# Loads in two halves with at most two of them outstanding, in a grouped-convolution block on 8 cores

## The chip, the cores and the metric

The kernel runs on the 8 cores of one Trainium2 chip, each with its own engines and on-chip memory, and with 16 DMA engines that move data between its memory and HBM. Every core does the same work on its own 4 of the 32 images. The time is in device microseconds of the slowest core.

## The reference

What is computed, for `x` of 32 x 56 x 56 x 512 floats, is one bottleneck block of a grouped convolution network with G = 8 groups and B = 128 inner channels:

```python
h = group_conv1x1(x, w1, b1)                 # 512 -> 128 channels, 8 groups
h = relu(bn(h, bn1))
h = channel_shuffle(h, G)
h = bn(depthwise3x3(h, dw_w, dw_b), bn2)     # 'SAME', 9 taps per channel
h = bn(h, bn3)
h = bn(group_conv1x1(h, w2, b2), bn4)        # 128 -> 512 channels
return relu(x + h)
```

`bn` is `gamma * (x - mean) * rsqrt(var + 0.001) + beta` with given statistics.

## The kernel before

Channels lie on the 128 partitions. A core's 4 images are cut into 18 chunks of rows: 14 rows each (1568 KB of `x`), but 7 rows (784 KB) for the first two and the last two. Image 0 is chunks 0 to 4, image 1 chunks 5 to 8, image 2 chunks 9 to 12, image 3 chunks 13 to 17. The 512 channels of a pixel are KC = 4 blocks of 128, and in a chunk the four blocks lie one behind the other, so that half a chunk is two blocks of channels. `x_sb` holds all of the core's input, so no load ever waits for a buffer; only the last chunk's place serves for constants first, until `w2_ready`.

For a chunk c, TensorE (PE) makes the first convolution (`conv1`, L465), which needs all four blocks of the chunk; ScalarE (ACT) writes `r_sb` from it (L311) and, on some chunks, the centre tap into `s_sb` (L322); VectorE (DVE) adds the other eight taps (`early` and `late`, four each, L408). Then for each block k, ACT seeds a PSUM bank with `x` and the bias (L332), PE adds the second convolution to it (`conv2`, L478), and ACT writes the result over `x` in `x_sb` (L338). DVE does this last step for chunk 17 (L444). The order on PE and ACT is the list `TURNS`, which the change leaves as it is.

All transfers are issued by SyncE (SP) in one program order: the constants, all 18 loads, then all stores. Load c waits until load c - 3 has landed (`OUTSTANDING`), store c until the results are there and, after the first four, until store c - 3 has landed; the first four stores wait for loads 14 to 17. Chunks 9 to 14 are stored in two halves, the others whole. A transfer is cut over the 16 DMA engines, and its semaphore reaches 16 when all of them have landed their part.

Of the kernel before, what the change touches and what calls it, by code (L numbers as in the profile page):

```python
# [16 lines left out]
KC = C // P  # L17
# [19 lines left out]
N_CHUNKS = len(CHUNKS)  # L37

PAIRS = 4
SEEDS_AHEAD = 2  # L40
OUTSTANDING = 3

LEADS = [9, 5, 4, 3, 3, 4, 4, 4, 5, 4, 4, 5, 4, 4, 4, 4, 4, 4]
R_BEFORE = [1, 3]
# [4 lines left out]
LATE_TAPS = [(-1, 1), (1, 0), (1, -1), (1, 1)]  # L49
N_EARLY, N_LATE = len(EARLY_TAPS), len(LATE_TAPS)  # L50


TAP0 = 0
DW_B, G2, B2, M2, G3, B3, M3, C1_B, G1, B1, M1 = range(9, 20)
# [8 lines left out]
def pixels(c):  # L63

    return (CHUNKS[c][2] - CHUNKS[c][1]) * W


def first_pixel(c):
    return CHUNKS[c][0] * H * W + CHUNKS[c][1] * W


def place(c):
    return KC * first_pixel(c)
# [52 lines left out]
def build(nc, x, consts, out):  # L126
    ctx = ExitStack()
    with ctx:
# [3 lines left out]
        def sem(name):  # L132
            return ctx.enter_context(nc.semaphore(name))
# [21 lines left out]

        ps = ctx.enter_context(nc.psum_tensor("ps", [P, 8, C], FP32))

        loaded = [sem(f"loaded{c}") for c in range(N_CHUNKS)]
        stored = [sem(f"stored{c}") for c in range(N_CHUNKS)]
        consts_in = sem("consts_in")  # L160
        filled = sem("filled")
# [22 lines left out]
        def dram(buf, c, lo=0, hi=KC):  # L184

            whole = buf[first_pixel(c) * C:(first_pixel(c) + pixels(c)) * C].rearrange("(p f) -> p f", p=P)
            return whole[:, lo * pixels(c):hi * pixels(c)]

        def on_chip(c, lo=0, hi=KC):
            return x_sb[:, place(c) + lo * pixels(c):place(c) + hi * pixels(c)]  # L190
# [22 lines left out]
        def s_rows(lo, hi):  # L213
            return s_sb[:, lo * W:hi * W]

        def tap_column(dr, dc):
            k = TAP0 + 3 * (dr + 1) + dc + 1
            return par[:, k:k + 1]

        @block.sync  # L220
        def _(sp):
            def load(c):
                sp.dma_start(on_chip(c), dram(x, c)).then_inc(loaded[c], 16)  # L223

            def store(c):
                for lo, hi in store_parts(c):
                    if c == N_CHUNKS - 1:
                        sp.wait_ge(last_out_ready, hi)
                    else:
                        sp.wait_ge(out_ready, c * KC + hi)  # L230
                    sp.dma_start(dram(out, c, lo, hi), on_chip(c, lo, hi)).then_inc(stored[c], 16)

            sp.dma_start(const_sb[:, :], consts).then_inc(consts_in, 16)  # L233
            for c in range(N_CHUNKS):
                if c >= OUTSTANDING:
                    sp.wait_ge(loaded[c - OUTSTANDING], 16)
                if c == N_CHUNKS - 1:
                    sp.wait_ge(w2_ready, 1)
                load(c)
            for c in range(N_CHUNKS):  # L240
                if c <= OUTSTANDING:
                    sp.wait_ge(loaded[N_CHUNKS - 1 - OUTSTANDING + c], 16)
                else:
                    sp.wait_ge(stored[c - OUTSTANDING], 16 * len(store_parts(c - OUTSTANDING)))
                store(c)
            for c in range(N_CHUNKS):
                sp.wait_ge(stored[c], 16 * len(store_parts(c)))
# [47 lines left out]
        @block.scalar  # L295
        def _(act):
            act.wait_ge(sqrt_in, 1)
            nc.scalar.activation(sq_out[:, :], sq_in[:, :], ACT.Sqrt).then_inc(sqrt_done, 1)  # L298

            def copy_w2(t):  # L300
                act.wait_ge(w2_scaled, 1)
                nc.scalar.copy(w2_sb[:, :], ps[:, 2 * (t % PAIRS)]).then_inc(w2_ready, 1)  # L302

            def relu_r(t, c):
                image, lo, hi = CHUNKS[c]
                if c == 0:
                    act.wait_ge(bn1_ready, 1)
                if image:
                    act.wait_ge(tapped_late, late_taps_below(c))
                act.wait_ge(c1_done, c + 1)  # L310
                nc.scalar.activation(by_bank(r_rows(lo, hi)), pair(t), ACT.Relu, bias=bias1,  # L311
                                     scale=scale1).then_inc(r_ready, 1)

            def centre(c):
                image, lo, hi = CHUNKS[c]
                if c == CENTRES_BY_ACT[0]:
                    act.wait_ge(taps_ready, 1)
                    act.wait_ge(beta_ready, 1)
                if image:
                    act.wait_ge(c2_done, KC * (rows_used_by(c)[-1] + 1))  # L320
                act.wait_ge(r_ready, c + 1)
                nc.scalar.activation(s_rows(lo, hi), r_rows(lo, hi), ACT.Identity, bias=beta,  # L322
                                     scale=tap_column(0, 0)).then_inc(centred_act, 1)

            def seed(t, u):
                c, k = u // KC, u % KC
                if u == 0:
                    act.wait_ge(bias4_ready, 1)
                    act.wait_ge(banks_open, 2 * PAIRS)
                wait_for_pair(act, t)  # L330
                act.wait_ge(loaded[c], 16)
                nc.scalar.activation(pair(t), by_bank(on_chip(c, k, k + 1)), ACT.Identity,  # L332
                                     bias=bias4[:, k:k + 1]).then_inc(seeded, 1)

            def relu_x(t, u):
                c, k = u // KC, u % KC
                act.wait_ge(c2_done, u + 1)
                nc.scalar.activation(by_bank(on_chip(c, k, k + 1)), pair(t), ACT.Relu).then_inc(out_ready, 1)  # L338

            for t, (kind, n) in enumerate(TURNS):  # L340
                ahead = TURNS[t + SEEDS_AHEAD] if t + SEEDS_AHEAD < len(TURNS) else ("", 0)
                if ahead[0] == "x":
                    seed(t + SEEDS_AHEAD, ahead[1])
                if kind == "r":
                    relu_r(t, n)
                elif kind == "x" and n < (N_CHUNKS - 1) * KC:
                    relu_x(t, n)
                elif kind == "w2":
                    copy_w2(t)
                for c in CENTRES_BY_ACT:  # L350
                    if t == centre_turn(c):
                        centre(c)
# [94 lines left out]
        @block.tensor  # L447
        def _(pe):
            def scale_w2(t):

                pe.wait_ge(tables, 3 + 2 * KC)
                wait_for_pair(pe, t)
                for k in range(KC):
                    pe.wait_ge(diagonal_ready, k + 1)
                    last = nc.tensor.matmul(ps[:, 2 * (t % PAIRS), k * P:(k + 1) * P], w2_wide[:, k * P:(k + 1) * P],  # L455
                                            diagonal[:, k], start=(k == 0), stop=True, skip_group_check=True)
                last.then_inc(w2_scaled, 1)

            def conv1(t, c):
                pe.wait_ge(loaded[c], 16)  # L460
                wait_for_pair(pe, t)
                for h in range(pixels(c) // HALF):
                    for k in range(KC):
                        at = place(c) + k * pixels(c) + h * HALF
                        last = nc.tensor.matmul(bank(t, h)[2 * MID * k:2 * MID * (k + 1)], w1_sb[:, k],  # L465
                                                x_sb[:, at:at + HALF], start=True, stop=True)
                last.then_inc(c1_done, 1)

            def conv2(t, u):
                c, k = u // KC, u % KC  # L470
                if u == 0:
                    pe.wait_ge(w2_ready, 1)
                if k == 0:
                    pe.wait_ge(tapped_late, N_LATE * (c + 1))
                pe.wait_ge(seeded, u + 1)
                for h in range(pixels(c) // HALF):
                    top = CHUNKS[c][1] + h * HALF_ROWS
                    last = nc.tensor.matmul(bank(t, h), w2_sb[:, k * P:(k + 1) * P], s_rows(top, top + HALF_ROWS),  # L478
                                            start=False, stop=True, skip_group_check=True)
                last.then_inc(c2_done, 1)  # L480


            pe.wait_ge(filled, 1)
            for b in range(2 * PAIRS):
                nc.tensor.matmul(ps[:, b], zeros[0:1, 0:P], zeros[:, :], start=True, stop=True).then_inc(banks_open, 1)  # L485
            pe.wait_ge(consts_in, 16)
            for t, (kind, n) in enumerate(TURNS):
                if kind == "r":
                    conv1(t, n)
                elif kind == "x":  # L490
                    conv2(t, n)
                else:
                    scale_w2(t)
# [52 lines left out]
```

## Time and profile before

| | |
|---|---|
| median of 3 runs | 157.75 us (157.63 to 159.01) |
| profiled execution | 157.69 us |
| span on the slowest core (6) | 156.0 us |
| spans of the 8 cores | 154.0 to 156.0 us |
| DMA queue, share of 16 engines | 96.8% |
| PE, DVE, ACT busy | 82%, 85%, 82% |

The page shows one execution on the slowest core. Times within it count from the span's start. Busy shares are averages over the whole span; the stretches in which transfers or arithmetic hold the kernel are read from the views by time.

### The profile page before, as it was taken

How to read it: one execution, taken by the hardware profiler on the slowest of the kernel's cores; microseconds unless marked ns; L12 is line 12 of the kernel's file. 1: busy time of each engine (PE TensorE's matmuls, PEld its weight loads, DVE VectorE, ACT ScalarE, POOL GpSimd, SP SyncE). 2: the span in 40 equal slices, each digit the busy share in tenths (PEclk: the TensorE clock that was granted, in tenths of full speed). 3: DMA queues.
4: the chain of work that ended last, by engine and by line, in shares of the span. 5: the costliest groups of instructions: out<-in, count | busy, mean ns of one | idle time of the engine just before them, and what ended most of it. 6: DMA issues, size and time to landing. Idle time of an engine off the chain costs nothing.

```text
span 156.0 us, 1703 instructions; the slowest of 8 cores (154.0 to 156.0 us)
## 1 busy us (share of the span) xinstructions
PE 127.4 (82%) x528; PEld 53.9 (35%) x528; DVE 132.1 (85%) x172; ACT 127.2 (82%) x172; POOL 8.1 (5%) x30
## 2 busy tenths in 40 slices
PE   6251977988999999999999998999995959799400
PEld 2000342333434433344434433444352525453100
DVE  0639579999999999999999999999999999994400
ACT  3015188999999999999999999999998989999100
POOL 4286000000000000000000000000000000000000
PEclk9999999999999999999999999999999999999975
DMA  3999999999999999999999999999999999999992
GB/s 73 251 318 315 344 318 335 354 345 333 338 343 318 357 367 336 325 322 347 336 391 421 351 345 357 357 351 338 353 339 344 345 347 350 346 351 357 360 343 111
DMA packets 6200, 51.60 MB, mean 331 GB/s; under 512 B 688, under 2 KB 816, under 8 KB 3376
## 3 DMA queue, kind: packets, MB, share of 16 engines
q1 hardware_dynamic: 6192, 51.50, 96.8%
q8 instruction: 4, 0.07, 0.2%
q14 instruction: 4, 0.03, 0.1%
HBM read 25.81 MB, written 25.69 MB: 330 GB/s over the span
## 4 chain that ended last, share of the span: by engine, by line
DVE 58%; issue 16%; DMA 9%; PE 6%; ACT 4%; SPq 1%; DVEq 0%
DVE s_sb L408 55%; DMA x_sb<-x 9%; PE ps L478 4%; DVE s_sb L396 2%; PE ps L465 2%; ACT x_sb L338 1%; ACT ps L332 1%; ACT s_sb L322 1%; ACT r_sb L311 1%; SPq L223 1%; DVE x_sb L444 0%; SPq L233 0%; DVEq L415 0%
## 5 line engine op out<-in xcount | busy, mean ns | idle before, releaser
L408 DVE SCALAR_TENSOR_TENSOR s_sb<-r_sb,const_sb,s_sb 128x770 f32<-128x770 f32 (+7 forms) x144 | 123.3, 921 | 4.3 <-ACT r_sb L311 2.1
L478 PE MATMUL ps<-s_sb,w_sb 128*128 128x392 f32 x256 | 96.2, 511 | 8.6 <-DVE s_sb L408 4.9
L478 PEld LDWEIGHTS ps<-s_sb,w_sb 128*128 128x128 f32 x256 | 44.5, 189 | 60.4 <-ACT ps L332 21.3
L332 ACT ACTIVATE ps<-x_sb,work_sb 128x784 f32<-128x784 f32 (+1 forms) x72 | 64.9, 903 | 0.3 <-POOL work_sb L293 0.3
L338 ACT ACTIVATE x_sb<-ps 128x784 f32<-128x784 f32 (+1 forms) x68 | 53.8, 820 | 2.0 <-PE ps L478 1.8
L465 PE MATMUL ps<-x_sb,const_sb 128*32 128x392 f32 x256 | 27.5, 544 | 8.5 <-DMA x_sb<-x 8.5
L311 ACT ACTIVATE r_sb<-ps,work_sb 128x784 f32<-128x784 f32 (+1 forms) x18 | 17.6, 980 | 12.6 <-PE ps L465 12.5
L465 PEld LDWEIGHTS ps<-x_sb,const_sb 128*32 128x32 f32 x256 | 6.8, 114 | 26.6 <-issue 17.5
L322 ACT ACTIVATE s_sb<-r_sb,work_sb,const_sb 128x784 f32<-128x784 f32 (+1 forms) x11 | 11.4, 1038 | 0.1
L396 DVE TENSOR_SCALAR s_sb<-r_sb,const_sb,work_sb 128x784 f32<-128x784 f32 (+1 forms) x7 | 4.4, 626 | 3.3 <-ACT r_sb L311 3.3
L485 PE MATMUL ps<-s_sb 1*128 1x512 bf16 x8 | 3.6, 623 | 1.4 <-POOL s_sb L262 1.4
L444 DVE TENSOR_SCALAR x_sb<-ps 128x392 f32<-128x392 f32 x4 | 2.3, 567 | 2.6 <-PE ps L478 2.5
L368 DVE TENSOR_SCALAR sq_in<-const_sb 128x7 f32<-128x7 f32 x1 | 0.2, 172 | 3.7 <-DMA const_sb<-consts 3.7
L290 POOL TENSOR_SCALAR x_sb<-x_sb,work_sb 128x128 f32<-128x128 f32 x4 | 2.9, 738 | 0.1
L455 PEld LDWEIGHTS ps<-x_sb 128*128 128x128 f32 x8 | 1.7, 317 | 1.3 <-issue 1.3
L485 PEld LDWEIGHTS ps<-s_sb 1*128 1x128 bf16 x8 | 1.0, 133 | 3.1 <-issue 1.7
L298 ACT ACT_TABLE_LOAD x1 | 1.3, 1283 | 0.8 <-PEq L532 0.8
L455 PE MATMUL ps<-x_sb 128*128 128x128 f32 x8 | 1.9, 412 | 0.0
L287 POOL COPY x_sb<-const_sb 64x16 f32<-64x16 f32 x8 | 1.8, 222 | 0.5
L298 ACT ACTIVATE sq_out<-sq_in 128x7 f32<-128x7 f32 x1 | 0.2, 208 | 1.8 <-DVE sq_in L368 1.8
L302 ACT COPY w_sb<-ps 128x512 f32<-128x512 f32 x1 | 0.6, 566 | 0.0
L262 POOL MEMSET s_sb<- 1x512 bf16 x1 | 0.5, 516 | 0.3 <-POOLq L532 0.3
(29 smaller groups left out, 6.1 us busy)
## 6 DMA issues: line engine op xcount, KB each, us to landing
x_sb<-x SPq DMA_DIRECT2D x14, 1568.0 KB, 14.3
out<-x_sb SPq DMA_DIRECT2D x16, 784.0 KB, 11.2
out<-x_sb SPq DMA_DIRECT2D x8, 1568.0 KB, 13.7
x_sb<-x SPq DMA_DIRECT2D x4, 784.0 KB, 9.0
const_sb<-consts SPq DMA_DIRECT2D x1, 117.5 KB, 2.9
```

The costliest lines, as they stand in the source:

```text
L290: nc.gpsimd.tensor_scalar(diagonal[:, k], ident, scale4[:, k:k + 1], None, ALU.mult)\
L311: nc.scalar.activation(by_bank(r_rows(lo, hi)), pair(t), ACT.Relu, bias=bias1, scale=scale1).then_inc(r_ready, 1)
L322: nc.scalar.activation(s_rows(lo, hi), r_rows(lo, hi), ACT.Identity, bias=beta, scale=tap_column(0, 0)).then_inc(centred_act, 1)
L332: nc.scalar.activation(pair(t), by_bank(on_chip(c, k, k + 1)), ACT.Identity, bias=bias4[:, k:k + 1]).then_inc(seeded, 1)
L338: nc.scalar.activation(by_bank(on_chip(c, k, k + 1)), pair(t), ACT.Relu).then_inc(out_ready, 1)
L396: nc.vector.tensor_scalar(s_rows(lo, hi), r_rows(lo, hi), tap_column(0, 0), beta, ALU.mult, ALU.add).then_inc(centred_dve, 1)
L408: nc.vector.scalar_tensor_tensor(dst, rows(r_rows(lo + dr, hi + dr), dc), tap_column(dr, dc), dst, ALU.mult, ALU.add).then_inc(done, 1)
L444: nc.vector.tensor_scalar(by_bank(on_chip(N_CHUNKS - 1, k, k + 1)), pair(TURNS.index(("x", u))), 0.0, None, ALU.max).then_inc(last_out_rea ...
L455: last = nc.tensor.matmul(ps[:, 2 * (t % PAIRS), k * P:(k + 1) * P], w2_wide[:, k * P:(k + 1) * P], diagonal[:, k], start=(k == 0), stop=T ...
L465: last = nc.tensor.matmul(bank(t, h)[2 * MID * k:2 * MID * (k + 1)], w1_sb[:, k], x_sb[:, at:at + HALF], start=True, stop=True)
L478: last = nc.tensor.matmul(bank(t, h), w2_sb[:, k * P:(k + 1) * P], s_rows(top, top + HALF_ROWS), start=False, stop=True, skip_group_check= ...
L485: nc.tensor.matmul(ps[:, b], zeros[0:1, 0:P], zeros[:, :], start=True, stop=True).then_inc(banks_open, 1)
```

## The change

Chunks 0 to 4 are loaded as before. From chunk 5 on, each load is cut into two, blocks 0 and 1 and blocks 2 and 3 of the channels, so there are 31 load pieces instead of 18: 784 KB each for chunks 5 to 15, 392 KB each for chunks 16 and 17. Each piece has its semaphore. SP issues piece n, from piece 6 on, when piece n - 2 has landed on all engines; pieces 3 to 5 wait for the one three places back as before. Everything that waited for a chunk (ACT's seed, PE's first convolution) waits for both of its pieces. The first four stores wait for pieces 27 to 30.

```diff
+WHOLE_LOADS = 5
+LOAD_PARTS_OUT = 2
...
+LOADS = ([(c, 0, KC) for c in range(WHOLE_LOADS)]
+         + [(c, lo, lo + KC // 2) for c in range(WHOLE_LOADS, N_CHUNKS) for lo in (0, KC // 2)])
...
-        loaded = [sem(f"loaded{c}") for c in range(N_CHUNKS)]
+        loaded = [sem(f"loaded{n}") for n in range(len(LOADS))]
...
+        def wait_for_load(eng, c):
+
+            for n, (chunk, lo, hi) in enumerate(LOADS):
+                if chunk == c:
+                    eng.wait_ge(loaded[n], 16)
...
-            def load(c):
-                sp.dma_start(on_chip(c), dram(x, c)).then_inc(loaded[c], 16)
+            def load(n):
+                c, lo, hi = LOADS[n]
+                sp.dma_start(on_chip(c, lo, hi), dram(x, c, lo, hi)).then_inc(loaded[n], 16)
...
-            for c in range(N_CHUNKS):
-                if c >= OUTSTANDING:
-                    sp.wait_ge(loaded[c - OUTSTANDING], 16)
-                if c == N_CHUNKS - 1:
+            for n in range(len(LOADS)):
+                if n > WHOLE_LOADS:
+                    sp.wait_ge(loaded[n - LOAD_PARTS_OUT], 16)
+                elif n >= OUTSTANDING:
+                    sp.wait_ge(loaded[n - OUTSTANDING], 16)
+                if LOADS[n][0] == N_CHUNKS - 1:
                     sp.wait_ge(w2_ready, 1)
-                load(c)
+                load(n)
             for c in range(N_CHUNKS):
                 if c <= OUTSTANDING:
-                    sp.wait_ge(loaded[N_CHUNKS - 1 - OUTSTANDING + c], 16)
+                    sp.wait_ge(loaded[len(LOADS) - 1 - OUTSTANDING + c], 16)
...
-                act.wait_ge(loaded[c], 16)
+                wait_for_load(act, c)
...
-                pe.wait_ge(loaded[c], 16)
+                wait_for_load(pe, c)
```

On SP, the first loads before (columns per partition in each row; `loadedN` is the semaphore of load N, that is of chunk N):

```order
L223 DMA x_sb<-x 128x1568 x2
L223 DMA x_sb<-x 128x3136
L223 DMA x_sb<-x 128x3136 [waits loaded0]
L223 DMA x_sb<-x 128x3136 [waits loaded1]
L223 DMA x_sb<-x 128x3136 [waits loaded2]
L223 DMA x_sb<-x 128x3136 [waits loaded3]
L223 DMA x_sb<-x 128x3136 [waits loaded4]
```

The same place in the changed kernel, where `loadedN` is the semaphore of piece N:

```order
L235 DMA x_sb<-x 128x3136
L235 DMA x_sb<-x 128x3136 [waits loaded0]
L235 DMA x_sb<-x 128x3136 [waits loaded1]
L235 DMA x_sb<-x 128x1568 [waits loaded2]
L235 DMA x_sb<-x 128x1568 [waits loaded4]
L235 DMA x_sb<-x 128x1568 [waits loaded5]
L235 DMA x_sb<-x 128x1568 [waits loaded6]
```

Where three chunks were in the queue, there are two halves from piece 6 on, which waits for the whole chunk 4.

On SP, the end of the loads and the first stores before:

```order
L223 DMA x_sb<-x 128x3136 [waits loaded12]
L223 DMA x_sb<-x 128x1568 [waits loaded13]
L223 DMA x_sb<-x 128x1568 [waits w2_ready,loaded14]
L231 DMA out<-x_sb 128x1568 [waits out_ready,loaded14]
L231 DMA out<-x_sb 128x1568 [waits out_ready,loaded15]
L231 DMA out<-x_sb 128x3136 [waits out_ready,loaded16]
L231 DMA out<-x_sb 128x3136 [waits out_ready,loaded17]
```

And in the changed kernel:

```order
L235 DMA x_sb<-x 128x1568 [waits loaded24]
L235 DMA x_sb<-x 128x784 [waits loaded25]
L235 DMA x_sb<-x 128x784 [waits loaded26]
L235 DMA x_sb<-x 128x784 [waits w2_ready,loaded27]
L235 DMA x_sb<-x 128x784 [waits w2_ready,loaded28]
L243 DMA out<-x_sb 128x1568 [waits out_ready,loaded27]
L243 DMA out<-x_sb 128x1568 [waits out_ready,loaded28]
L243 DMA out<-x_sb 128x3136 [waits out_ready,loaded29]
L243 DMA out<-x_sb 128x3136 [waits out_ready,loaded30]
```

The last four load pieces are quarters of a full chunk, and the first two stores follow the last of them with nothing left to wait for.

## Rows read from the trace of the kernel before

**Rows 1.** The page, its head, and DMA over the span in 40 slices.

```profile
span 156.0 us, 1703 instructions; the slowest of 8 cores (154.0 to 156.0 us)
...
DMA  3999999999999999999999999999999999999992
GB/s 73 251 318 315 344 318 335 354 345 333 338 343 318 357 367 336 325 322 347 336 391 421 351 345 357 357 351 338 353 339 344 345 347 350 346 351 357 360 343 111
DMA packets 6200, 51.60 MB, mean 331 GB/s; under 512 B 688, under 2 KB 816, under 8 KB 3376
...
HBM read 25.81 MB, written 25.69 MB: 330 GB/s over the span
```

**Rows 2.** Busy time by stretch (us from the span's start), core 6; DMA share and GB/s last.

```profile
core 6: us, PE busy (x) PEld busy (x) DVE busy (x) ACT busy (x) POOL busy (x), PEclk, DMA share, GB/s
...
26.00:74.00 48.00, 45.43 (x218) 18.57 (x218) 47.65 (x52) 47.55 (x64) 0.00 (x0) 1.00 1.00 339
74.00:86.00 12.00, 11.93 (x46) 5.41 (x45) 11.86 (x14) 12.00 (x16) 0.00 (x0) 1.00 1.00 382
86.00:120.00 34.00, 31.25 (x128) 13.64 (x127) 33.61 (x38) 33.95 (x44) 0.00 (x0) 1.00 1.01 349
120.00:147.00 27.00, 22.96 (x70) 10.89 (x68) 23.49 (x34) 23.37 (x35) 0.00 (x0) 1.00 1.02 350
```

**Rows 3.** The page, the chain that ended last, by engine.

```profile
DVE 58%; issue 16%; DMA 9%; PE 6%; ACT 4%; SPq 1%; DVEq 0%
```

**Rows 4.** The same chain in order of time: start us, us, what.

```profile
34.06 0.03 DVE s_sb L408
...
41.67 0.04 DVE s_sb L408
...
48.99 0.03 DVE s_sb L408
...
145.92 0.57 DVE x_sb L444
```

**Rows 5.** SP's issues, 147 to 156 us: start us, us, what.

```profile
147.51 0.33 SPq L231 DMA_DIRECT2D out<-x_sb  x1
```

**Rows 6.** Who waited for whom on SP: us in total, times, longest.

```profile
SPq L223 <- DMA x_sb<-x: 65.8, 15, 5.6
SPq L231 <- DMA out<-x_sb: 42.0, 12, 4.2
```

**Rows 7.** The line of the loads, ns min/median/max of one issue.

```profile
L223 SPq DMA_DIRECT2D x_sb<-x x18: 328/328/432, 1.2 to 73.3; - x18
```

**Rows 8.** Instructions in order of time, 35.9 to 36.3 us; in brackets the idle before.

```profile
36.07 0.33 SPq L223 DMA_DIRECT2D x_sb<-x  x1
...
36.09 0.54 PE L465 MATMUL ps<-x_sb,const_sb 128*32 128x392 f32 x4 [0.63 <-DMA x_sb<-x]
```

**Rows 9.** ACT in order of time, 36.5 to 40 us.

```profile
38.26 1.02 ACT L311 ACTIVATE r_sb<-ps,work_sb 128x784 f32<-128x784 f32 x1
```

**Rows 10.** SP's first issue, 0 to 2 us.

```profile
0.80 0.38 SPq L233 DMA_DIRECT2D const_sb<-consts  x1
```

**Rows 11.** DMA busy tenths in 40 slices of 0.1 us, 0 to 4 us.

```profile
DMA  0000000000000000014995961090990943321399
```

**Rows 12.** The page, DMA issues: count, KB each, median us to landing.

```profile
x_sb<-x SPq DMA_DIRECT2D x14, 1568.0 KB, 14.3
...
const_sb<-consts SPq DMA_DIRECT2D x1, 117.5 KB, 2.9
```

**Rows 13.** DMA from 80 to 85 us.

```profile
DMA packets 359, 2.15 MB, mean 429 GB/s; under 512 B 41, under 2 KB 41, under 8 KB 335
```

**Rows 14.** DMA busy tenths in 40 slices of 0.15 us, 150 to 156 us.

```profile
DMA  9598959989989699787652431211101100000000
```

**Rows 15.** SP's issues, 77 to 82.5 us; the last of the three ends the stretch.

```profile
77.72 4.92 SPq L231 DMA_DIRECT2D out<-x_sb  x3
```

## Prediction

> **What bounds the kernel now.** I read the page's view by slices first. Its DMA row is at nine tenths from the second slice to the last but one, and the GB/s row stays between 315 and 421 from the third slice to the last but one [rows 1]. So the 16 DMA engines never run out of work: 51.6 MB pass in 156.0 us [rows 1], and the table of stretches shows how fast: 339 GB/s while only loads run (26 to 74 us), 382 GB/s in the 12 us where loads hand over to stores, 349 and 350 GB/s while only stores run [rows 2]. The sum of the transfers sets the end: 25.8 MB in, then 25.7 MB out [rows 1], one stream behind the other, because SyncE issues every load before the first store.
>
> The chain of waits names VectorE instead (58% of the span, L408) [rows 3], and that is the other half of the picture: DVE works 47.65 of the 48 us from 26 to 74 [rows 2], and the chain's last piece is DVE's at 145.92, 0.57 us long [rows 4]. The last store is issued at 147.51 [rows 5] and the span ends at 156.0. Its 784 KB are 2.37 us of traffic at 339 GB/s, so of the 8 us and more behind its issue most is the queue in front of it. The end therefore moves one for one with the transfers, later without limit, and earlier by some 4 us (156.0 - 147.51 = 8.5, less 2.37 and a turnaround of 1.0 to 2.5, worked out below) before the arithmetic would hold it.
>
> SyncE itself only waits: 65.8 us in 15 waits for loads, 4.4 us each, and 42.0 us for stores [rows 6]. Issuing is 0.33 us a load [rows 7].
>
> **What the change costs, part by part.** The profiled execution took 157.69 us (span 156.0 and 1.7 us around it), 0.06 us under the median of the three runs, 157.75; the sum is made against 157.69. One per cent, about what a measurement of this kernel can tell from no change, is 1.58 us.
>
> *Thirteen more DMAs and the second wait of PE and ACT.* 13 x 0.33 us on SP lie inside the 65.8 us in which it waits for loads anyway. PE and ACT now wait for two semaphores where one stood; both are set by the time the second half lands. Only for chunk 6 is PE at the landing: SP issues on a landing at 36.07 and L465 starts at 36.09 [rows 8]. Its r is written by ACT from 38.26 to 39.3 [rows 9]. DVE has 4 + 5 x 8 = 44 taps ahead of the first that reads it (a late tap of chunk 5); its steps of eight follow each other at 34.06, 41.67 and 48.99 in the chain [rows 4], the last of these being that tap. So a landing may be 9.7 us later before DVE waits. Zero for both. Without that cover it would be the delay itself, 1 us.
>
> *The shallower queue, steady part.* The gated loads are 24 halves' worth of 803 KB, 19.27 MB, 56.8 us at 339 GB/s [rows 2]. When half n-2 has landed on its last engine, half n-1 is still ahead of that engine: 803 KB / 339 GB/s = 2.37 us of cover. The turnaround (semaphore, SP, issue, first packet) must be shorter. No row shows it under load. From below: the constants are issued at 0.80 [rows 10] and their first packets move in the tenth of a us that begins at 1.7, 0.9 to 1.0 us later [rows 11]. From above: they have landed everywhere 2.9 us after issue [rows 12], less 120 KB / 339 GB/s = 0.35, so 2.5 us. At the lower end the last engine never runs dry; at the upper it loses 0.13 us per half, 24 x 0.13 = 3.1 us. Engines that are ahead run dry sooner, but the others can use that: in 80 to 85 us the same 16 engines move 429 GB/s [rows 13], so 339 needs 79% of them. I take 0, as the upper end contains the spread of 16 engines which the cover does not have to pay, and keep 0 to 3.1.
>
> *The quarter-sized pieces.* Chunks 16 and 17 have 7 rows, so their halves are 401 KB, with 1.18 us of cover. Three issues (pieces 28, 29, 30) have only such a piece ahead: 3 x (0 to 1.3) us, 0 to 3.9. I take 0.2. After piece 30 two stores follow at once and the queue is deep again.
>
> *The lead of the fast engines.* The engines end apart: in the last 6 us the DMA row begins to fall at 152.4 and reaches nothing at 154.8 [rows 14], so the first is 2.4 us ahead of the last, and adding up the tenths (50 tenths of 0.15 us = 0.75 us) the mean engine 1.6 us. Today nothing makes a fast engine wait, since the queue is 14.3 us deep from issue to landing [rows 12]. With the gate an engine can be ahead by cover minus turnaround, 0 to 1.4 us, before it idles; a mean lead of 0.7 us or less is left. The mean engine thus gives up 0.9 to 1.6 us once. If the lead grows back during 73 us of stores, the last engine pays that at the end; if it doesn't, nobody does. 0 to 1.6; I take 0.7.
>
> *The handover.* From 74 to 86 us 382 GB/s move against 344, the mean of before and behind: 0.46 MB, worth 1.3 us. That is the time in which some engines store while others still load. With a shorter lead the overlap is shorter: 0 to 1.3 us lost. I take 0.4.
>
> Half-sized pieces by themselves cost nothing in these rows: stores of 784 KB (120 to 147) run at 350 GB/s and those of 1568 KB (86 to 120) at 349 [rows 2]. The Trainium skill, "DMA: Bandwidth & Descriptors", section Rules for kernel authors, asks for at least 1 MiB per DMA for full bandwidth, which speaks against this change. By the trace it does not hold for pieces behind a queue; by its section on the anatomy of a DMA, 2.0 us fixed plus bytes at 436 GB/s, an estimate for one half alone is 3.8 us, and 24 halves strictly one after another would add 35 us. Two are in flight, so only its direction counts, and that is the second rival below.
>
> Sum: 157.69 + 0 + 0.2 + 0.7 + 0.4 = 158.99, so **159.0 us**, 0.8% over the median.
>
> **The rivals.** *The forecast*: the gate mostly holds the rate and costs 0 to 2.6 us (157.7 to 160.3). The change without any effect is its lower end: if turnaround and lead together stay under 2.37 us, the queue never shows a gap.
>
> *The gate starves the engines* (slower). Place: every half from chunk 5 on. It decides as soon as the turnaround passes 2.37 us less what the last engine's lag adds to it. Price: up to 3.1 us for the halves and 3.9 us for the quarters, over the 1.1 us of lead and handover: 157.69 + 8.1 = 165.8 at most; half of the unknown gives 162.3. For it: 2.9 us from issue to landing for a mere 117.5 KB [rows 12]. Against it: that was an empty queue at the program's start, and a fast engine's idle time can go to a slower one.
>
> *Aligned engines read better* (faster). Loads run at 339 GB/s and stores at 349 on the same engines; if holding all engines within one or two halves of the same region brings the reads to the stores' rate, 19.27 MB take 55.2 instead of 56.8 us: -1.6 us, 156.1. If the shorter lead also lasts to the end, up to 0.9 us more, 155.2. Against it: in the first slices, where the engines have had no time to drift apart, reads run at 318 and 315, below the later ones [rows 1].
>
> **How the numbers follow.** Forecast 0.55, starving 0.23, faster reads 0.22. Of the forecast 0.38 lies within 1% (up to 159.3) and 0.17 above; starving is all slower; of the faster reads 0.18 are beyond 1% and 0.04 within. So faster 0.18, same 0.42, slower 0.40. The range goes from 155.8, which leaves out the combined best case, to 163.0, which leaves out the upper part of the starving: 0.05 and 0.08 outside by my weights, the rest for what I have not thought of. Faster and slower both hold weight; the likeliest case by itself is 157.7 to 160.3.
>
> **What the next profile would show.** The forecast: DMA share in 26 to 74 us at 0.95 or more and GB/s 325 to 340; SP's waits for loads more in number and half as long; the first store issued a few us before the last load lands, with the last load landing about 1 us later than now, when the third of the stores from 77.72 on, which waits for it, is issued at 82.3 [rows 15]; DVE's chain unchanged, its last instruction at about 146; the peak above 400 GB/s at the handover lower or shorter. Starving would show as DMA share near 0.9 and GB/s under 320 in that stretch. Faster reads would show as 345 or more. The forecast is wrong if the end moves though the first store starts as before, or if DVE begins to wait.

## The result, and the profile after

The changed kernel takes 178.75 us (median of 4 runs, 176.33 to 179.93) where the kernel before takes 158.14: 20.6 us more, outside the range that was given. Two of the four runs (179.08 and 179.93 us) count as slow ones and are left out of the ratio, which is 1.118 with a 95% interval of 1.111 to 1.125. The two profiled executions, from which the readings below are taken, are 20.7 us apart (178.41 and 157.69).

The page of the changed kernel (head, DMA, the chain by engine, issues) against [rows 1, 3, 12]:

```profile
span 176.7 us, 1717 instructions; the slowest of 8 cores (171.3 to 176.7 us)
...
DMA  4999987888876966887885899999999999999995
GB/s 87 278 324 335 324 310 222 265 219 253 314 200 231 296 197 205 288 276 234 260 275 192 194 376 369 351 352 347 358 348 349 339 352 355 355 354 356 351 347 246
...
ACT 41%; PE 18%; issue 14%; DMA 8%; SPq 1%; DVE 0%; ACTq 0%
...
x_sb<-x SPq DMA_DIRECT2D x24, 784.0 KB, 6.5
```

The GB/s row tells it alone: from the seventh slice (26 us) to the twenty-third (102 us) it lies between 192 and 314, where it was 318 and more, and then it stands at 339 to 376 as before, up to the last slice. The loads are slow, the stores are not. The stretches of [rows 2]:

```profile
26.00:74.00 48.00, 42.41 (x213) 18.37 (x212) 47.65 (x52) 46.04 (x62) 0.00 (x0) 1.00 0.78 244
74.00:86.00 12.00, 11.94 (x48) 5.43 (x45) 11.86 (x14) 12.00 (x16) 0.00 (x0) 1.00 0.80 264
86.00:120.00 34.00, 33.34 (x133) 14.41 (x131) 33.62 (x38) 34.00 (x45) 0.00 (x0) 1.00 0.90 298
120.00:147.00 27.00, 23.16 (x69) 10.72 (x68) 23.28 (x34) 24.61 (x38) 0.00 (x0) 1.00 1.00 348
```

DMA share 0.78 and 244 GB/s against 1.00 and 339; VectorE works the same 47.65 us. This is the slowest core, 7. In the same execution the eight spans go from 171.3 to 176.7 us, and from 26 to 74 us the other cores load at 256 to 271 GB/s, where all eight had 339 to 343 before. So every core loses 16 us or more and the slowest sets the time; why cores 6 and 7 lie below the rest is not shown.

SyncE's issues in order of time, in two stretches: the fourth store, which waits for the last load as in [rows 15], and the last store as in [rows 5]:

```profile
104.49 0.33 SPq L243 DMA_DIRECT2D out<-x_sb  x1
...
168.37 0.33 SPq L243 DMA_DIRECT2D out<-x_sb  x1
```

And the last piece of the chain of waits, against [rows 4]:

```profile
145.78 0.57 DVE x_sb L458
```

The last load lands at 104.5 us instead of 82.3, 22.2 us later, and that holds the whole loss: from there to the end of the span it is 72.2 us, where it was 73.7. The arithmetic is done at 146.4, as before (146.5), and then the kernel waits 30 us for stores that started late. The chain by engine still starts from the last arithmetic and names ACT now; it says nothing of the end.

What happens in one turn of the gate (SyncE's wait for an earlier piece before it issues the next) shows in slices of 0.1 us from 48 to 52 us, with SyncE's issues at 48.39 and 50.28:

```profile
DMA  6796641131101989980984500045691919879191
GB/s 251 314 376 251 251 188 63 63 125 63 63 0 63 188 125 125 188 63 0 125 63 63 63 0 0 0 188 188 251 439 63 815 63 564 376 314 627 63 815 63
```

```profile
48.39 0.33 SPq L235 DMA_DIRECT2D x_sb<-x  x1
50.28 0.33 SPq L235 DMA_DIRECT2D x_sb<-x  x1
```

By 48.6 both pieces in flight are through on most engines; a share of 0.1 to 0.3 is left, a few of the 16. The issue at 48.39 came when the last engine had landed the older piece. Its first packets start at 49.3, 0.9 us later, as the lower bound in the prediction had it [rows 11]. But from 48.6 to 50.6 no slice has more than 190 GB/s, though the share is mostly 0.8 to 0.9 from 49.3 to 50.0. The flow, that is more than that, starts 2.2 us after the issue, and for these two microseconds the queue holds almost nothing else. The issues go in pairs: from 41.64 on they come at 43.52, 48.39, 50.28 and 54.92, so 1.9 us lie between the two of a pair, where the hole shown is, and then 4.6 to 4.9 us up to the next pair.

### The profile page after: what moved, and what is told of

Read it like the earlier page. It is cut to its first block, busy times and chain, and to the rows that moved or that the text cites. A ratio compares the mean times of both kernels' runs of the same rounds, so it can differ in the third digit from the quotient of the medians.

```text
span 176.7 us, 1717 instructions; the slowest of 8 cores (171.3 to 176.7 us)
## 1 busy us (share of the span) xinstructions
PE 126.8 (72%) x528; PEld 54.3 (31%) x528; DVE 132.0 (75%) x172; ACT 127.1 (72%) x172; POOL 8.0 (5%) x30
## 4 chain that ended last, share of the span: by engine, by line
ACT 41%; PE 18%; issue 14%; DMA 8%; SPq 1%; DVE 0%; ACTq 0%
ACT ps L346 20%; ACT x_sb L352 17%; PE ps L492 11%; DMA x_sb<-x 8%; PE ps L479 7%; ACT r_sb L325 3%; ACT s_sb L336 2%; SPq L235 0%; ACT w_sb L316 0%; DVE x_sb L458 0%; ACTq L225 0%; SPq L245 0%; ACTq L324 0%
## 5 line engine op out<-in xcount | busy, mean ns | idle before, releaser
L346 ACT ACTIVATE ps<-x_sb,work_sb 128x784 f32<-128x784 f32 (+1 forms) x72 | 68.5, 953 | 0.2 <-POOL work_sb L307 0.2
L352 ACT ACTIVATE x_sb<-ps 128x784 f32<-128x784 f32 (+1 forms) x68 | 56.9, 868 | 0.5 <-PE ps L492 0.5
L325 ACT ACTIVATE r_sb<-ps,work_sb 128x784 f32<-128x784 f32 (+1 forms) x18 | 18.1, 1004 | 14.1 <-PE ps L479 14.1
```

## The experiments

**Theory A**, formed on this trace: the loads go at the bytes outstanding over the time from issue to landing on the last engine. Two halves are 1.606 MB and land 6.5 us after issue: 247 GB/s, and 244 are seen. That alone is bookkeeping, since with a fixed number of bytes outstanding the rate is always those bytes over their time to landing. What the runs test is how this time changes with the depth of the queue and the size of the pieces. **The rivals**: B, halves read slowly by themselves; C and G, engines held in step slow each other; D, the number of pieces counts. All kernels are the changed one with the edit shown, unless the text says otherwise. The sets of runs were made on different chips, where the kernel before took 157.7 to 160.2 us. So ratios within a set are compared, and rates only roughly: out5, below, is as fast as the kernel before in its set and loads at 330 GB/s, not 339.

**Depth, with halves.** Gate six, three and four places back:

```diff
-LOAD_PARTS_OUT = 2
+LOAD_PARTS_OUT = 6      # halves6; 3 in halves3, 4 in halves4
```

> The changed kernel with the gate six pieces back instead of two: the same half-sized loads, but as many bytes outstanding as before the change (six halves, 4.8 MB). Theory A (too little in the queue): a half takes 6.5 us from issue to landing on the last engine, and the rate is the bytes outstanding over that time, 1.6 MB / 6.5 us = 247 GB/s; with six out the queue is never empty, so 339 GB/s in the load stretch and 157 to 159 us. Rival B (the halves themselves read slowly, being half rows of a chunk in HBM and twice the packets): the load stretch stays near 250 to 300 GB/s, 168 to 179 us.

> The changed kernel with the gate three pieces back instead of two: 2.4 MB outstanding. Theory A: 2.4 MB / 6.5 us = 370 GB/s, more than the 339 that the loads reach with a full queue, so the gate binds only now and then: 320 to 339 GB/s, 158 to 162 us. Rival B (halves read slowly): as the changed kernel less a little, 170 us and more. Rival C (engines held in step read the same regions at once and slow each other, whatever the queue): three halves keep them within 2.4 MB of each other, still well inside the 4.8 MB of before, so part of the loss stays, 165 to 172 us.

> The changed kernel with the gate four places back, 3.2 MB outstanding like whole2, where the loads ran at 319 GB/s between 26 and 74 us and the kernel took 3.0% longer than before. Theory A (more and smaller pieces of the same total keep the queue fuller): 322 to 332 GB/s, 1.5 to 2.5% over the kernel before. Rival B (bytes alone): 319 GB/s and 3%.

Measured, against the kernel before in the same set of runs: halves6 1.010 (1.005 to 1.015), halves4 1.012 (1.007 to 1.017), halves3 1.034 (1.029 to 1.039). The stretch from 26 to 74 us and the time to landing, for halves6, halves4 and halves3 in this order:

```profile
26.00:74.00 48.00, 45.88 (x217) 18.39 (x218) 47.65 (x52) 47.59 (x64) 0.00 (x0) 1.00 1.00 335
...
x_sb<-x SPq DMA_DIRECT2D x24, 784.0 KB, 14.5
```
```profile
26.00:74.00 48.00, 45.23 (x218) 18.84 (x217) 47.65 (x52) 47.57 (x64) 0.00 (x0) 1.00 1.00 326
...
x_sb<-x SPq DMA_DIRECT2D x24, 784.0 KB, 10.0
```
```profile
26.00:74.00 48.00, 46.24 (x219) 18.98 (x220) 47.68 (x52) 47.57 (x65) 0.00 (x0) 1.00 0.98 315
...
x_sb<-x SPq DMA_DIRECT2D x24, 784.0 KB, 7.6
```

The same halves, deeper, and 20 us shrink to under 2. So the depth is the main cause, and B falls; it keeps at most the 1% of halves6. Theory A had the order right; halves4 cost a little less than it expected, and halves3 came out slower: with three out the time to landing is not 6.5 but 7.6 us, so 2.41 MB / 7.6 = 317 GB/s, not 339. The time to landing thus grows before the queue is full, and the rate nears its full value gradually, between two and four halves. C expected 165 us and more of halves3, which took 162.92.

**The same 1.6 MB in other pieces.** Four quarters, or one whole chunk, outstanding:

```diff
-LOAD_PARTS_OUT = 2
+LOAD_PARTS_OUT = 4      # quarters4; whole1: 1, and KC // 1 below
...
-         + [(c, lo, lo + KC // 2) for c in range(WHOLE_LOADS, N_CHUNKS) for lo in (0, KC // 2)])
+         + [(c, lo, lo + KC // 4) for c in range(WHOLE_LOADS, N_CHUNKS) for lo in range(0, KC, KC // 4)])
```

> From chunk 5 on, loads go in four pieces of one block of channels each (392 KB, 196 KB for the last two chunks), and a piece is issued when the one four places back has landed: the same 1.6 MB outstanding as in the changed kernel, in smaller pieces. Theory A splits the 6.5 us of a half into what does not shrink with its size (turnaround, and the lag of the last engine behind the others, some 4 us together) and the transfer, 2.4 us; a quarter lands in 4 + 1.2 = 5.2 us or a little more, so 1.6 MB / 5.2 to 5.6 us = 287 to 309 GB/s: 24 halves' worth in 62 to 67 us instead of 78, 163 to 168 us. Theory A': only the bytes outstanding count and the time to landing does not shrink: 179 us, no change. Rival B (small pieces read slowly): over 180 us.

> Whole chunks as before the change, but from chunk 6 on a load is issued only when the one before it has landed: one whole chunk, 1.6 MB, outstanding, again the same bytes as in the changed kernel, in a single piece. Theory A: 4 us of turnaround and lag plus 4.7 us of transfer, 8.7 us per chunk (5.9 to 6.4 for the last two), 184 GB/s; 10 whole chunks lose 4.0 us each and two small ones about 4 each: 48 us, 203 to 210 us. Rival B (the halves are what reads slowly): whole rows are read, so only the turnaround of 1 to 2.5 us is lost per chunk, 12 x 1.75 = 21 us or less: 170 to 180 us.

Measured: quarters4 168.38 us, 1.069 (1.064 to 1.073); whole1 187.07 us, 1.187 (1.182 to 1.193). Quarters4, then whole1:

```profile
26.00:74.00 48.00, 44.73 (x217) 18.76 (x218) 47.68 (x52) 46.98 (x63) 0.00 (x0) 1.00 0.98 291
...
x_sb<-x SPq DMA_DIRECT2D x44, 392.0 KB, 5.4
```
```profile
26.00:74.00 48.00, 42.34 (x196) 17.90 (x196) 47.65 (x52) 44.16 (x60) 0.00 (x0) 0.96 0.61 220
...
x_sb<-x SPq DMA_DIRECT2D x14, 1568.0 KB, 7.3
```

Quarters4 came out at the upper end of what A said (5.4 us, 291 GB/s, 168.4 us against 163 to 168); A', by which the bytes alone count, wanted 179. Whole1 is slower than with halves, which B (170 to 180 us) could not have, but A's 203 to 210 missed: a chunk alone lands in some 7 us instead of 8.7. While busy its engines are faster, 220 / 0.61 = 361 GB/s against 339, so here a part of the idle time does come back as speed. The dead time stands plainly in whole1, 44 to 48 us in slices of 0.1 us, with the issue at 45.15:

```profile
DMA  5065000000000000000000000099097900044009
GB/s 251 0 251 208 0 0 0 0 0 0 0 0 0 0 0 0 0 0 0 0 0 0 0 0 0 0 376 251 0 627 125 376 0 0 0 125 125 0 0 753
```
```profile
45.15 0.33 SPq L235 DMA_DIRECT2D x_sb<-x  x1
```

The last packet ends at 44.4, SyncE issues 0.75 us later, the first packets start 1.45 us after that: 2.2 us of nothing, and the flow is not full by 48.

**A known delay in the gate.** GpSimd passes each landing on, after five short writes:

```diff
+            for n in range(WHOLE_LOADS + 1, len(LOADS)):          # GpSimd
+                pool.wait_ge(loaded[n - LOAD_PARTS_OUT], 16)
+                for _ in range(4):
+                    then(nc.gpsimd.memset(scratch[:, :], 0.0))
+                nc.gpsimd.memset(scratch[:, :], 0.0).then_inc(passed_on, 1)
+                pool.wait_ge(passed_on, n - WHOLE_LOADS)
...
-                    sp.wait_ge(loaded[n - LOAD_PARTS_OUT], 16)
+                    sp.wait_ge(passed_on, n - WHOLE_LOADS)
```

LOAD_PARTS_OUT is 2 in halves2_late and 6 in halves6_late.

> The changed kernel with a known delay put into the gate: GpSimd, which has nothing to do by then, waits for the landing, writes five times over 16 columns that nobody reads (about 0.2 us each, one behind the other, 1.0 to 1.4 us in all) and then lets SyncE issue. Theory A (the time from a landing to the next first packet lies on the path, once per two halves): a half takes 7.5 to 7.9 us from the landing that allows it to its own instead of 6.5, so 24 halves cost 24 x 0.5 to 0.7 = 12 to 17 us more: 190 to 196 us. Rival G (the engines are slowed by running in step, and the issue itself is covered by the other half in the queue): 178 to 181 us.

> The same delay in the gate of halves6, six halves outstanding. Theory A: the queue holds 14 us of work, so a microsecond more in the gate is hidden: within 1% of halves6, 158 to 160 us where the kernel before takes 157.7. If the writes on GpSimd cost something by themselves, it shows here.

Measured, in a set in which the kernel before took 160.1 us: halves2_late 1.162 (1.154 to 1.170), halves6_late 1.013 (1.010 to 1.016). In halves2_late the stretch, one passing-on, and the issue that it allows:

```profile
26.00:74.00 48.00, 42.13 (x208) 18.45 (x212) 47.65 (x52) 46.17 (x63) 8.33 (x71) 1.00 0.74 235
...
40.80 0.62 POOL L313 MEMSET scratch<- 128x16 f32 x4 [2.32 <-DMA x_sb<-x]
41.48 0.11 POOL L314 MEMSET scratch<- 128x16 f32 x1
```
```profile
41.62 0.33 SPq L237 DMA_DIRECT2D x_sb<-x  x1
```

The delay here is 0.82 us, less than the intended 1.0 to 1.4. The ratio rises from 1.118 to 1.162, which is 0.044 x 160.1 = 7.1 us (by the two intervals 5 to 9), of 25 x 0.82 / 2 = 10.3 if each pair of pieces paid it in full. At 186.18 us the kernel lies between A's 190 to 196, made for the longer delay, and the 178 to 181 of rival G, which expected no cost. With six out the delay, and with it the writes themselves, cost nothing that the intervals tell from halves6 (1.005 to 1.015 and 1.010 to 1.016). So the time between a landing and the next issue lies on the path with two out, and is hidden with six.

**Pieces and depth apart.** Quarters twelve back, and whole chunks two back (3.2 MB as in halves4):

```diff
-LOAD_PARTS_OUT = 2
+LOAD_PARTS_OUT = 12     # quarters12, with the LOADS of quarters4
...
-                    sp.wait_ge(loaded[n - LOAD_PARTS_OUT], 16)
+                    sp.wait_ge(loaded[max(n - LOAD_PARTS_OUT, 2 + (n - WHOLE_LOADS) // 4)], 16)
...
-         + [(c, lo, lo + KC // 2) for c in range(WHOLE_LOADS, N_CHUNKS) for lo in (0, KC // 2)])
+         + [(c, lo, lo + KC // 1) for c in range(WHOLE_LOADS, N_CHUNKS) for lo in range(0, KC, KC // 1)])   # whole2, with LOAD_PARTS_OUT = 2
```

The second term of the `max` lets the first quarters wait for the chunk three places back.

> Quarter-sized load pieces as in quarters4, but gated twelve places back, 4.8 MB outstanding as before the change. It separates the size of the pieces from the depth of the queue. In quarters4 the engines' busy share was 0.98 and yet only 291 GB/s moved, so an empty queue cannot be read from the share there. Theory A (depth): with a full queue the quarters read at 325 to 339 GB/s and the kernel takes 158 to 161 us. Rival B (small pieces read slowly by themselves): 290 to 305 GB/s again, 165 to 169 us.

> Whole chunks, the next one issued when the one two places back has landed: 3.2 MB outstanding, in two pieces as in the changed kernel. Theory A (the rate is the bytes outstanding over the time to landing): whole1 landed a chunk alone in 7.0 us, and a chunk behind another one takes a little longer, 9 to 9.8, so 327 to 339 GB/s, 158 to 161 us. Rival D (it is the number of pieces that counts, two being too few to hide the turnaround whatever their size): the engines fall idle for 1.5 us or more per chunk as in whole1, 280 GB/s, 170 us.

Measured (the kernel before 160.2 us in this set): quarters12 1.028 (1.021 to 1.034), whole2 1.030 (1.024 to 1.036). Quarters12, then whole2, 26 to 74 us and the handover:

```profile
26.00:74.00 48.00, 45.25 (x218) 18.58 (x217) 47.65 (x52) 47.54 (x65) 0.00 (x0) 1.00 0.99 320
74.00:86.00 12.00, 11.93 (x46) 5.30 (x45) 11.86 (x14) 12.00 (x16) 0.00 (x0) 1.00 0.90 293
```
```profile
26.00:74.00 48.00, 45.25 (x218) 18.78 (x218) 47.65 (x52) 47.54 (x64) 0.00 (x0) 1.00 1.00 319
74.00:86.00 12.00, 11.93 (x45) 5.32 (x44) 11.86 (x14) 12.00 (x16) 0.00 (x0) 1.00 0.82 236
```

Both theories miss a little. Quarters behind a full queue are far better than quarters4 (A), yet slower than halves6, which leaves B a share: up to 1% for halves and 3% for quarters. Whole2 was at 319 GB/s, below A's 327 to 339 and far from D's 280, and loses more at the handover (236 GB/s), probably because the last small chunks leave too little in the queue. With the same 3.2 MB out, halves4 lost 1.2% and whole2 3.0%, so bytes alone, the rival of halves4, do not set the time either: more and smaller pieces serve better, until their own price shows.

**Two attempts at a faster kernel**, both edits of the kernel before. The handover's 429 GB/s [rows 13] suggested loads and stores in turn:

```diff
+            moves = [("load", c) for c in range(LOADS_AHEAD)]     # LOADS_AHEAD = 7
+            for c in range(N_CHUNKS):
+                moves += [("load", c + LOADS_AHEAD)] if c + LOADS_AHEAD < N_CHUNKS else []
+                moves += [("store", c)]                           # each waits for the one three back
...
-OUTSTANDING = 3          # the other attempt, out5
+OUTSTANDING = 5
```

> The kernel before the change, with another order on SyncE alone: seven loads, then load and store in turn (load 7, store 0, load 8, store 1, ...), each transfer issued when the one three places back has landed. It follows from the handover row: 429 GB/s moved there while some engines loaded and others stored, against 339 and 349 for one kind alone. Theory E (reads and writes at once pass faster): eleven pairs of 3.2 MB at some 400 GB/s are 88 us, from 35 us on, then 9.6 MB of stores at 350, 27 us: the transfers are done at 150, where the last result is made at 146.5 and its store needs some 4 to 5 us more: 152 to 155 us in all. Rival F (the peak at the handover is an effect of the switch, and mixed traffic runs at 340 to 350 like the rest): 157 to 160 us, or more where SyncE waits for a result with a load behind it.

> The kernel before with OUTSTANDING = 5 instead of 3, for loads and stores: whole chunks, 8 MB in the queue. The load rate rose with the depth in the runs so far (whole chunks: 220 GB/s with one out, 319 with two, 339 with three), so it may not be at its top: theory A' expects 340 to 348 GB/s for the loads, half to one and a half us off, ratio 0.99 to 1.0. Rival H (three are already full): the same time, ratio 1.0 within 0.3%.

Measured: mixed7 1.034 (1.026 to 1.043), out5 1.000 (0.997 to 1.002). Mixed7 loads and stores in turn from its first store, issued at 31.46 us, to its last load at 122.64:

```profile
26.00:74.00 48.00, 45.10 (x202) 17.99 (x202) 46.83 (x51) 47.59 (x65) 0.00 (x0) 1.00 1.01 319
74.00:86.00 12.00, 6.71 (x26) 2.96 (x27) 9.92 (x12) 5.23 (x8) 0.00 (x0) 0.72 0.98 331
86.00:120.00 34.00, 27.52 (x123) 13.10 (x125) 33.65 (x38) 30.25 (x38) 0.00 (x0) 0.96 0.96 333
```

Theory E's 400 GB/s did not come: mixed traffic runs at 319 to 333 GB/s, no faster than loads alone and below the 340 to 350 of rival F, at a DMA share of 0.96 to 1.01. SyncE now waits for results with loads behind them (27.1 us in 10 waits, as F had allowed for), and PE and ACT wait for loads (5.23 of 12 us busy on ACT). Out5 in the stretch of loads:

```profile
26.00:74.00 48.00, 45.62 (x217) 18.32 (x217) 47.65 (x52) 47.62 (x65) 0.00 (x0) 1.00 1.00 330
```

Rival H holds: three chunks are already a full queue, and the 340 to 348 GB/s of the other theory did not come. No version tried beats the kernel before.

## Why the prediction was wrong

The bound was right: the DMA engines, one for one. So were the zeros for 13 more issues and for the second waits of PE and ACT: DVE's 47.65 us of 48 and its last instruction at 145.78 (145.92 before) did not move.

**The step that failed is the steady part of the shallower queue**, taken as 0 and bounded by 3.1 us. Measured are 22.2 us up to the landing of the last load, the quarter pieces (0.2 in the sum) among them: 19.27 MB at 244 GB/s are 79.0 us against 56.8. Per half the forecast had 0.13 us at most, and some 0.9 were paid. Three sentences of the step are at fault.

- It let the last engine of piece n-2 have the whole of piece n-1 ahead of it, 2.37 us, and left out how long the others had been done. The gate opens at the last engine, and at 48.39 most were within 0.2 us of running out. Read so, cover is to be counted from the engines that run dry first, turnaround from the one that lands last.
- It read the turnaround up to the first packet, 0.9 to 1.0 us, or up to 2.5 as an end that "contains the spread of 16 engines which the cover does not have to pay". The first packet did come after 0.9 us; the flow came after 2.2. The same sight was in [rows 11]: behind the first packets at 1.7 us the DMA row goes on with gaps for two microseconds.
- It gave the idle time back to the other engines, by 429 GB/s in [rows 13]. When most engines wait for the same landing there are few to give it to: 244 / 0.78 = 313 GB/s while busy, not more than 339. (In whole1 some of it did come back, 361.)

A nearer number was to be had from the trace of the kernel before. Its first load, 784 KB behind nothing but the constants, landed 6.3 us after issue, the minimum that the view of the loads gave beside its median of 13.7:

```profile
DMA to landing us min/median/max: 6.3/13.7/15.3
```

Two halves out over 6.3 us are 255 GB/s, 24 x (3.15 - 2.37) = 18.7 us, 176.4 us in all. That it comes so close is in part luck: in the changed kernel the same first load, issued at 1.23, let the fourth go at 8.27, and by 7.0 us the loss would be 27. The rule gives the size of the loss. The second rival, starving, was the right mechanism with chance 0.23, priced at 165.8 at most because it added only 0.13 us per half; its sign in the next profile, a share near 0.9 and under 320 GB/s, came more strongly than it said.

**The lead and the handover**, +0.7 and +0.4, went the other way: from the last load's landing to the end of the span the changed kernel needs 72.2 us, 1.5 less than before. This was not tested by itself and rests on one trace of each kernel; the tail of the span is shorter, as its DMA row from 171 to 177 us (0.15 us a slice) shows beside [rows 14]:

```profile
DMA  8987997998999979989999769455120000000000
```

It falls from 174.3 to 175.5, in half the time. So an even start may have shortened the stores' tail, as the third rival thought it might; its faster reads did not come.

That engines land apart makes the gate dearer is read from the trace, not shown by a run: a gate that opens at 8 of 16 engines was not tried, since a count below the full one can be met by a load that has only partly landed and is not a wait to build on.

On the sentence on small pieces: the Trainium skill, "DMA: Bandwidth & Descriptors", section Rules for kernel authors, wants 1 MiB or more per DMA. The prediction set that aside by the stores' rows. Behind a full queue halves6 and quarters12 lose 1.0% and 2.8%, so for loads it holds in a small measure. The anatomy of one DMA on the same page of the Trainium skill, from which the prediction took 2.0 us of fixed cost, is for one that GpSimd issues, and it puts most of that time behind the last byte. On SyncE's queue, in whole1, the hole was 2.2 us, near that sum, but only 0.75 us of it lay before the issue and 1.45 us behind it.

## What to carry to other kernels

Where a transfer is issued on the landing of an earlier one, the rate is the bytes outstanding over the time from issue to landing on the last engine. To estimate it, take that time from the shortest landing that the trace has for such a piece, not from its first packet and not from its share of the bandwidth; with two pieces of 0.8 MB and 6.5 us that was 244 GB/s of 339. This does for a queue that runs dry, and says too little where it nearly holds, since the time to landing grows with the depth: by 6.3 us three halves would cost nothing, and they cost 3.4%. Four halves out still cost 1.2%; five whole chunks gained nothing over three.

## What the runs showed beyond that

A full DMA share does not prove a full rate: quarters4 moved 291 GB/s at a share of 0.98. That the share counts packets which are open and wait is read from this and not shown. And the 429 GB/s at the handover did not come back where loads and stores take turns: there they pass at 319 to 333.
